# Weighted feature sums turned round, with seven products for eight in most steps

## The chip, the cores and the metric

The kernel runs on one core of one Trainium2 chip. The metric is the device time of one execution in microseconds (us), of which lower is better; the kernel before has a median of 2097.39 us over three runs.

## What is computed

`x` is 8192 x 256, `adj` is 8192 x 8192 of integers, and two weight matrices of 128 x 256 are given. The reference, cut to what matters:

```python
Qn = _cos_normalize(features @ Wq.T)
Kn = _cos_normalize(features @ Wk.T)
att = jnp.where(adj > 0, Kn @ Qn.T, NEG)
att = jax.nn.softmax(att, axis=1)
prop_fea = att @ features
adj_mask = (jnp.sum(adj, axis=1) > 0).astype(features.dtype)[:, None]
prop_fea = adj_mask * prop_fea + (1.0 - adj_mask) * features
x = _layernorm(x + 0.5 * prop_fea + 0.5 * features, axis=-1)
```

So each row of the result is a softmax-weighted sum of all 8192 feature rows, mixed with the row itself and normalised.

## The kernel before, in words

The 8192 output rows are cut into 16 blocks of 512 rows. Each block goes over all 8192 feature rows in 32 steps of 256, that is two tiles of 128. Every 32-bit number that meets TensorE is split into a high and a low half of 16 bits, and three of the four products of halves are kept. Block 0 also projects, normalises and splits the features, and prepares queries, keys and features for all later blocks.

One step (`n`, counted over all blocks) goes through four engines:

- TensorE, `scores(n)`: six matmuls of 512 columns into one half of `sc` (lines 699 to 701).
- ScalarE, `exps(n)`: exponentials of 128 x 1024 into `ex` (line 357). Then `high(n-1)`, the 16-bit copy `ph` (line 352), and `pack`, which turns a piece of the adjacency matrix into bytes (line 346).
- VectorE, `masks(n)`: exponentials times mask (line 471). Then `low(n-1)`, which leaves `pl = ex - ph` (line 477), and in every second step a transposition of the mask (line 462).
- TensorE, `weighted(n-3)`: the weighted sums of an earlier step, since `LAG` is 3. `ph` and `pl` are the operands that are loaded as weights, in pieces of 128 of the 512 output rows, and the features `xc` stream past: 512 columns (high and low halves side by side) for `ph`, 256 columns (high alone) for `pl`. The output rows are on the partitions of `acc`.

So the lines 732 and 733 stand eight times each in a step. Block 0 (`weighted_0`, lines 718 to 722) and block 15 (`joint_tile`, lines 743 to 745) have 24 matmuls of 256 columns in place of 8 of 512 and 8 of 256.

`ex`, `ph` and `pl` have four slots each (`EB`). The order on each engine is written out by hand, step by step, and the engines meet on semaphores that count steps: `scores_ready`, `exp_done`, `masked`, `hi_done`, `lo_done` and `av_done` (the weighted sums of a step are in). After a block its sums are copied out of `acc` by ScalarE (`copy_acc`, four copies, line 374), and VectorE makes the output rows of the block before from them during the first eight steps: `row_factors`, `row_x`, `row_prop`, `row_stats`, `row_moments`, `row_norm`. GpSimd takes the power -1/2 of the variance (line 313), and the DMA queue of SyncE stores the block.

The program of each engine is a loop over the blocks 2 to 14, which holds one turn of eight steps written out and an inner loop of three more turns over a second written-out turn; the blocks 1 and 15 are spelled out apart (`turns`).

Of the kernel before, what the change touches and what calls it, by code (L numbers as in the profile page):

```python
# [10 lines left out]
def adjacency_attention(nc, x, x_t, adj, w_t_q, w_t_k, out):  # L11

# [9 lines left out]
    N, D = x.shape  # L22
    H = w_t_q.shape[1]
    P = 128
# [13 lines left out]
    LAG = 3  # L38
    LAG_0 = 2
    AHEAD = 4  # L40
# [15 lines left out]
    with ctx:  # L56
# [7 lines left out]
        xc = sb("xc", [P, N // P, 2 * D], FP16)  # L64
# [31 lines left out]
        rstd = sb("rstd", [P, TB], FP32)  # L96

# [5 lines left out]

        acc = ctx.enter_context(nc.psum_tensor("acc", [P, TB, 512], FP32))
        sc = ctx.enter_context(nc.psum_tensor("sc", [P, 2, STEP, ROWS], FP32))

        acc_0 = acc[:, 0:2, :].rearrange("p a (t d) -> p (a t) d", d=D)
# [28 lines left out]
        FIN = 5 + 1 + 3 * TB + 7  # L136
# [3 lines left out]
        acc_ready, acc_copied = sem("acc_ready"), sem("acc_copied")  # L140
        last_sums, last_fin, last_x, last_x_done = sem("last_sums"), sem("last_fin"), sem("last_x"), sem("last_x_done")
# [9 lines left out]
        def turns(eng, turn, last_apart=False):  # L151

            ends = STEPS - TURN if last_apart else STEPS
            turn(1, 0)
            with_loop(eng, TURN, STEPS, TURN, lambda m: turn(1, m))

            def whole(i):
                turn(i, 0)
                with_loop(eng, TURN, STEPS, TURN, lambda m: turn(i, m))
            with_loop(eng, 2, BLOCKS - 1, 1, whole)  # L160
            turn(BLOCKS - 1, 0)
            with_loop(eng, TURN, ends, TURN, lambda m: turn(BLOCKS - 1, m))
            if last_apart:
                turn(BLOCKS - 1, ends)
# [14 lines left out]
        def _(sp):  # L179
# [75 lines left out]
            def later_block(i, first=0, more_k=True):  # L255
                for c0 in range(first, 8, 2):
# [6 lines left out]
                for c0 in range(8, CHUNKS, 2):  # L263
                    loads(i, c0)
# [9 lines left out]
        def _(pool):  # L274
# [6 lines left out]
            nc.gpsimd.memset(xc[:, :, DF:D], 1.0).then_inc(const_set, 1)  # L281
            nc.gpsimd.memset(xc[:, :, D + DF:2 * D], 0.0).then_inc(const_set, 1)
# [14 lines left out]
            def x_low(h):  # L297
                b, t = h // 2, 2 * (h % 2)
                pool.wait_ge(x_hi, h + 1)
                nc.gpsimd.tensor_tensor(xc[:, TB * b + t:TB * b + t + 2, D:D + DF], xs[b % 2][:, t:t + 2, 0:DF],  # L300
                                        xc[:, TB * b + t:TB * b + t + 2, 0:DF], ALU.subtract).then_inc(x_lo, 1)
# [9 lines left out]
            def rows_std(i):  # L311
                pool.wait_ge(fin, FIN * (i + 1))
                nc.gpsimd.tensor_tensor(rstd[:], var_e[:], minus_half[:], ALU.pow).then_inc(rstd_ready, 1)  # L313
            with_loop(pool, 0, BLOCKS - 1, 1, rows_std)
            for g in range(2):
                two = slice(2 * g, 2 * g + 2)
                pool.wait_ge(last_var, g + 1)
                nc.gpsimd.tensor_tensor(rstd[:, two], var_e[:, two], minus_half[:, two], ALU.pow).then_inc(last_rstd, 1)

        @block.scalar  # L320
        def _(act):
# [14 lines left out]
            def x_high(h):  # L336
                b, t = h // 2, 2 * (h % 2)
                act.wait_ge(x_diff, h + 1)
                nc.scalar.copy(xc[:, TB * b + t:TB * b + t + 2, 0:DF], xs[b % 2][:, t:t + 2, 0:DF]).then_inc(x_hi, 1)
# [20 lines left out]
            def copy_acc_0():  # L360

                for u in range(2):
                    act.wait_ge(k_stored[u], 16 * (BLOCKS // 2 - 1))
                act.wait_ge(av_done, STEPS)
                for a in range(2):
                    nc.scalar.copy(acc_s[:, 2 * a:2 * a + 2, 0:D], acc_0[:, 2 * a:2 * a + 2, :]).then_inc(acc_copied, 2)  # L366

            def copy_acc(i):
                for t in range(TB):
                    if t < TB - 1:  # L370
                        act.wait_ge(acc_ready, (TB - 1) * (i - 1) + t + 1)
                    else:
                        act.wait_ge(av_done, STEPS * (i + 1))
                    nc.scalar.copy(acc_s[:, t, :], acc[:, t, :]).then_inc(acc_copied, 1)
# [32 lines left out]
            def turn(i, m0):  # L407
                n0 = STEPS * i + m0
                for s in range(TURN):
                    n = n0 + s  # L410
                    exps(n, s)
                    high(n - 1, (s - 1) % EB)
# [6 lines left out]
                    if isinstance(m0, int) and m0 == 0 and s == LAG - 1:  # L419
                        if isinstance(i, int) and i == 1:  # L420
                            copy_acc_0()
                        else:
                            copy_acc(i - 1)
            turns(act, turn, last_apart=True)
            high(TOTAL - 1, (TOTAL - 1) % EB)
            act.wait_ge(x_loaded, LOAD * BLOCKS)
# [8 lines left out]
        def _(dve):  # L435
# [47 lines left out]
            def row_factors(i, halves=True):  # L483
                dve.wait_ge(acc_copied, TB * (i + 1))
                sums = acc_s[:, :, DF]
                nc.vector.tensor_scalar(half_m[:], sums, 0.0, 0.5, ALU.is_gt, ALU.mult).then_inc(fin, 1)
                nc.vector.tensor_scalar(r_max[:], sums, 1e-30, None, ALU.max).then_inc(fin, 1)
                dve.wait_ge(fin, chained(i, 2))
                nc.vector.tensor_scalar(x_fac[:], half_m[:], -1.0, 2.0, ALU.mult, ALU.add).then_inc(fin, 1)
                nc.vector.reciprocal(r_inv[:], r_max[:]).then_inc(fin, 1)  # L490
                dve.wait_ge(fin, chained(i, 4))
                last = nc.vector.tensor_tensor(r_half[:], r_inv[:], half_m[:], ALU.mult)
                if halves:
                    last.then_inc(fin, 1)

                    nc.vector.tensor_tensor(acc_s[:, :, 0:DF], acc_s[:, :, 0:DF], acc_s[:, :, D:D + DF], ALU.add)\
                      .then_inc(fin, 1)
                else:
                    last.then_inc(fin, 2)

            def row_x(i):
                dve.wait_ge(fin, chained(i, 6))
                dve.wait_ge(x_loaded, LOAD * (i + 1))
                dve.wait_ge(y_free, LOAD * (i + 1))
                if isinstance(i, int) and i == 0:

                    dve.wait_ge(x_lo, STEPS)
                for t in range(TB):
                    nc.vector.tensor_scalar(y[:, t, :], x_row[:, t, :], x_fac[:, t:t + 1], None, ALU.mult)\
                      .then_inc(fin, 1)  # L510

            def row_prop(i):
                for t in range(TB):
                    dve.wait_ge(fin, chained(i, 6 + t + 1))
                    nc.vector.scalar_tensor_tensor(y[:, t, 0:DF], acc_s[:, t, 0:DF], r_half[:, t:t + 1], y[:, t, 0:DF],
                                                   ALU.mult, ALU.add).then_inc(fin, 1)

            def row_stats(i):
                for t in range(TB):
                    dve.wait_ge(fin, chained(i, 6 + TB + t + 1))  # L520
                    nc.vector.bn_stats(stats[:, t, :], y[:, t, :]).then_inc(fin, 1)

            def row_moments(i):
                k = 6 + 3 * TB
                dve.wait_ge(fin, chained(i, k))
# [315 lines left out]
```

## Time and profile before

| what | value |
|---|---|
| median of three runs | 2097.39 us (2095.82 to 2097.72) |
| the profiled execution | 2096.97 us |
| its span, first to last instruction | 2095.2 us |
| TensorE matmuls | 2072.3 us busy, 12160 instructions |
| TensorE weight loads | 1212.9 us busy, beside the matmuls |
| VectorE | 1568.2 us busy |
| ScalarE | 1577.9 us busy |
| GpSimd | 135.4 us busy |
| granted TensorE clock, mean | 0.999 |

The profiled execution takes 1.8 us more than its span. Busy times of matmuls overlap (each is longer than the distance from its start to that of the next), so a length of TensorE work is read from starts, not from busy times. A row of the timeline gives the start, the length, the engine, the line and the operation, then the idle time before it and what ended that, in brackets.

### The profile page before, as it was taken

To read this page: it belongs to the slowest core of one execution; us is meant where nothing else is said; L and a number is where in the kernel's file an instruction comes from. 1 tells how busy PE (TensorE), PEld (TensorE's weight loads), DVE (VectorE), ACT (ScalarE), POOL (GpSimd) and SP (SyncE) were. 2 spreads that over 40 slices of the span, in tenths; PEclk is the share of its full clock that TensorE was granted. 3 is DMA by queue.
4 is the path that set the end of the run, shared out by engine and by line. 5 is a ranking of instruction groups with operands and counts; after the bars stand their busy time and mean duration, and the time that the engine had idled before them with its cause. 6 is when DMAs were issued, how large, how long until landed. Compare 5 with 4: busy or idle time off the path is not lost.

```text
span 2095.2 us, 38809 instructions
## 1 busy us (share of the span) xinstructions
PE 2072.3 (99%) x12160; PEld 1212.9 (58%) x12160; DVE 1568.2 (75%) x1915; ACT 1577.9 (75%) x1727; POOL 135.4 (6%) x123
## 2 busy tenths in 40 slices
PE   7999999999999999999999999999999999999998
PEld 5777555555555555555555555555555555555676
DVE  6888877768686776867768686776868677686776
ACT  6777777777777777777777777777777777777775
POOL 4455000000000000000000000000000000000000
PEclk9999999999999999999999999999999999999999
DMA  9777866767667676766767666676766767676673
GB/s 191 196 187 186 167 140 131 166 136 156 134 142 156 131 163 138 156 131 140 160 126 165 140 150 136 140 162 130 158 140 133 156 136 163 131 156 140 137 151 65
DMA packets 557398, 310.16 MB, mean 148 GB/s; under 512 B 20272, under 2 KB 545584, under 8 KB 557360
## 3 DMA queue, kind: packets, MB, share of 16 engines
q1 hardware_dynamic: 556624, 309.15, 68.7%
q10 hardware_dynamic: 736, 0.52, 0.1%
q8 instruction: 21, 0.34, 0.1%
q14 instruction: 17, 0.14, 0.0%
HBM read 297.53 MB, written 12.06 MB: 148 GB/s over the span
## 4 chain that ended last, share of the span: by engine, by line
PE 97%; DMA 1%; DVE 1%; issue 0%; ACT 0%; SPq 0%; POOL 0%; POOLq 0%; DVEq 0%; ACTq 0%
PE acc L732 37%; PE acc L733 19%; PE sc L701 10%; PE sc L700 10%; PE sc L699 10%; PE acc L674 3%; PE acc L744 1%; PE acc L743 1%; PE acc L745 1%; PE acc L718 1%; PE acc L722 1%; PE acc L720 1%; PE acc L686 1%; DMA k_split<-acc_s 0%; DMA raw<-adj 0%
## 5 line engine op out<-in xcount | busy, mean ns | idle before, releaser
L732 PE MATMUL acc<-xc,ph 128*128 (+1 forms) x3584 | 1189.0, 379 | 1.9 <-ACT acc_s L366 1.9
L471 DVE SCALAR_TENSOR_TENSOR ex<-mask,ex 128x1024 f32<-128x1024 int8 x512 | 646.2, 1262 | 480.7 <-ACT ex L357 478.8
L733 PE MATMUL acc<-xc,pl 128*128 (+1 forms) x3584 | 976.9, 273 | 0.0
L357 ACT ACTIVATE ex<-sc 128x1024 f32<-128x1024 f32 x512 | 524.7, 1025 | 461.1 <-PE sc L701 460.1
L477 DVE TENSOR_TENSOR pl<-ex,ph 128x1024 f16<-128x1024 f32 x512 | 624.8, 1220 | 0.0
L732 PEld LDWEIGHTS acc<-xc,ph 128*128 128x128 f16 x3584 | 350.6, 98 | 425.5 <-issue 2.3
L346 ACT ACTIVATE packed<-raw 128x1024 int8<-128x1024 int32 x512 | 542.5, 1060 | 1.7 <-DMA raw<-adj 1.7
L352 ACT CAST ph<-ex 128x1024 f16<-128x1024 f32 x512 | 531.7, 1038 | 0.4 <-DVE ex L471 0.4
L733 PEld LDWEIGHTS acc<-xc,pl 128*128 128x128 f16 x3584 | 350.7, 98 | 87.8
L699 PE MATMUL sc<-kk,qh 128*128 (+1 forms) x1024 | 388.1, 379 | 0.0
L700 PE MATMUL sc<-kk,qh 128*128 (+1 forms) x1024 | 388.1, 379 | 0.0
L701 PE MATMUL sc<-kk,ql 128*128 (+1 forms) x1024 | 388.1, 379 | 0.0
L462 DVE STREAM_TRANSPOSE mask<-packed 128x512 int32<-128x512 int32 x256 | 180.1, 703 | 0.8 <-ACT packed L346 0.8
L701 PEld LDWEIGHTS sc<-kk,ql 128*128 (+1 forms) x1024 | 100.2, 98 | 120.8
L699 PEld LDWEIGHTS sc<-kk,qh 128*128 (+1 forms) x1024 | 100.2, 98 | 114.0 <-DVE kk L456 0.2
L313 POOL TENSOR_TENSOR rstd<-var_e,minus_half 128x4 f32<-128x4 f32 x15 | 28.9, 1928 | 1747.1 <-DVE var_e L534 1747.1
L700 PEld LDWEIGHTS sc<-kk,qh 128*128 (+1 forms) x1024 | 100.2, 98 | 66.3
L674 PE MATMUL acc<-w_t,xt 128*128 128x256 f32 x256 | 63.9, 394 | 9.1 <-DMA w_t<-w_t_k 5.5
L718 PE MATMUL acc<-xc,ph 128*128 128x256 f16 x256 | 69.8, 273 | 0.7 <-DVE pl L477 0.6
L744 PE MATMUL acc<-xc,ph 128*128 (+1 forms) x256 | 69.8, 273 | 0.0
L722 PE MATMUL acc<-xc,pl 128*128 128x256 f16 x256 | 69.8, 273 | 0.0
L745 PE MATMUL acc<-xc,pl 128*128 (+1 forms) x256 | 69.8, 273 | 0.0
(75 smaller groups left out, 789.2 us busy)
## 6 DMA issues: line engine op xcount, KB each, us to landing
raw<-adj SPq DMA_DIRECT2D x1024, 256.0 KB, 4.6
x_row<-x SPq DMA_DIRECT2D x96, 128.0 KB, 3.7
xt<-x_t SPq DMA_DIRECT2D x15, 512.0 KB, 5.9
out<-y SPq DMA_DIRECT2D x60, 128.0 KB, 3.9
y<-x SPq DMA_DIRECT2D x32, 128.0 KB, 2.7
k_split<-acc_s SPq DMA_DIRECT2D x14, 256.0 KB, 5.3
kk<-k_split SPq DMA_DIRECT2D x14, 256.0 KB, 4.2
xt<-x_t SPq DMA_DIRECT2D x2, 256.0 KB, 4.1
```

The costliest lines, as they stand in the source:

```text
L346: nc.scalar.activation(packed[:, slot, g * part:g * (part + 1), :], raw[slot][:, g * part:g * (part + 1), :], ACT.Sign).then_inc(adj_packe ...
L352: nc.scalar.copy(ph[:, slot, :], ex[:, slot, :]).then_inc(hi_done, 1)
L357: nc.scalar.activation(ex[:, s % EB, :], sc[:, (s + 1) % 2].rearrange("p a n -> p (a n)"), ACT.Exp, scale=1.0 / SCALE ** 2).then_inc(exp_d ...
L462: nc.vector.transpose(mask[:, slot].rearrange("p r b -> p (r b)").bitcast(INT32), packed[:, slot].rearrange("p g w -> p (g w)").bitcast(IN ...
L471: nc.vector.scalar_tensor_tensor(both, mask[:, slot, :, STEP * pair:STEP * (pair + 1)].rearrange("p n a -> p a n"), 0.0, both, ALU.is_gt, ...
L477: nc.vector.tensor_tensor(pl[:, slot, :], ex[:, slot, :], ph[:, slot, :], ALU.subtract)\
L674: last = nc.tensor.matmul(qk_p(h)[:, 2 * H * j:2 * H * (j + 1)], xt[:, b % 2, d, at:at + P], w_t[:, d, :], start=(d == 0), stop=(d == DH - 1))
L699: nc.tensor.matmul(place, q_hi, k_hi, start=True, stop=False)
L700: nc.tensor.matmul(place, q_hi, k_lo, start=False, stop=False)
L701: last = nc.tensor.matmul(place, q_lo, k_hi, start=False, stop=True)
L732: nc.tensor.matmul(acc[:, t, :], ph[:, slot, cols], x_both, start=(first and u == 0), stop=False)
L733: last = nc.tensor.matmul(acc[:, t, 0:D], pl[:, slot, cols], x_hi_u, start=False, stop=(stop and u == STEP - 1))
```

## The change

The operands change places. The features become the loaded operand (128 x 128 pieces of `xh`, the high halves, and of `xl`, the low halves), and `ph` and `pl` stream past with 512 columns, one for each output row of the block. `acc` then holds features on the partitions and output rows along the columns, in two banks for the two halves `f` of the features. A plain step is 12 matmuls of 512 columns (`plain`).

In the steps 10 to 31 of the blocks 1 to 14 the product of high exponentials by low features is made otherwise. For one step it is a product of a 2 x 2 arrangement of blocks of features (two tiles, two feature halves) by a 2 x 2 arrangement of blocks of exponentials (two tiles, two halves of 256 output rows), eight products of 256 columns. `strassen` makes seven products of 256 columns instead, from sums and differences of the blocks. The feature sums `t_sum` are made once, by VectorE in the first eight steps of block 1 (`t_sums`, 16 bits). The sums of exponentials are made by VectorE for two steps at a time (`s_sums`: one subtraction of 1024 columns and two of 512, all 16-bit operands), into the room of `xt`. The other products of such a step (`direct`) are 8 matmuls of 512 columns. `strassen` comes one step later than `direct` (`LAG_S` is 4). Four of the seven products gather in banks 2 and 3 and are added to the sums in `add`, five additions of VectorE per block.

After each block the sums are turned back: `to_rows`, eight TensorE transpositions of 128 x 128 of 32 bits into `sc`, after `scores` of step 6 of the next block, and one ScalarE copy of 128 x 1024 (`copy_z`). The row work after it moves to steps 7 to 16, and `scale_x` and `norm_rows` (two tiles per step) go from VectorE to ScalarE. The block's four copies are split over two steps. In SyncE's queue the store of a block comes after adjacency chunk 11 instead of chunk 7. The loops over turns are gone: `turns` spells out all 32 steps of a block, in the loop over blocks 2 to 14 too. At the very end the last step's sums are copied, turned back by eight transpositions and then finished for all four row tiles together, where before tiles 0 and 1 were finished beside the matmuls of tiles 2 and 3.

```diff
+    LAG_S = 4
+    E_ROWS = 6
+    PLAIN = 10
...
-        def turns(eng, turn, last_apart=False):
-            ends = STEPS - TURN if last_apart else STEPS
-            turn(1, 0)
-            with_loop(eng, TURN, STEPS, TURN, lambda m: turn(1, m))
+        def turns(eng, turn):
             def whole(i):
-                turn(i, 0)
-                with_loop(eng, TURN, STEPS, TURN, lambda m: turn(i, m))
+                for m in range(0, STEPS, TURN):
+                    turn(i, m)
+            whole(1)
             with_loop(eng, 2, BLOCKS - 1, 1, whole)
...
+            def s_sums(i, n, e):
+                dve.wait_ge(av_done, n - 4)
+                dve.wait_ge(hi_done, n)
+                slot = (e - 2) % EB
+                pair = ph[:, slot:slot + 2, :].rearrange("p w (k c) -> p w k c", k=4)
+                a11, a12 = pair[:, :, 0, :], pair[:, :, 2, :]
+                s3_s1 = sums[:, slot // 2, :, 0:2, :]
+                s1, s2, s4 = [sums[:, slot // 2, :, k, :] for k in (1, 2, 3)]
+                nc.vector.tensor_tensor(s3_s1, pair[:, :, 0:2, :], pair[:, :, 1:4:2, :], ALU.subtract).then_inc(s_made, 1)
+                dve.wait_ge(s_made, made + 1)
+                nc.vector.tensor_tensor(s2, a11, s1, ALU.subtract).then_inc(s_made, 1)
+                dve.wait_ge(s_made, made + 2)
+                nc.vector.tensor_tensor(s4, a12, s2, ALU.subtract).then_inc(s_made, 1)
...
+            def strassen(i, n, m, first=False, last_step=False):
+                slot = m % EB
+                pe.wait_ge(s_made, SUMS * (PAIRS * (i - 1) + (m - PLAIN) // 2 + 1))
...
+                product(c11, b21, a12)
+                bank_0 = product(c21, t4, a22)
+                bank_1 = product(c12, b22, s4)
+                product(m1, b11, a11, first)
+                bank_2 = product(m6, t2, s2)
+                product(m5, t1, s1, first)
+                bank_3 = product(m7, t3, s3)
...
+                    if e == E_ROWS:
+                        if one:
+                            pe.wait_ge(acc_copied, TB)
+                        else:
+                            pe.wait_ge(c_added, ADDS * (i - 1))
+                        pe.wait_ge(exp_done, n)
+                        to_rows(0).then_inc(z_ready, 1)
...
+                    elif e < LAG:
+                        m = STEPS - LAG + e
+                        direct(n - LAG, m)
+                        strassen(i - 1, n - LAG_S, m - 1)
+                        if e == LAG - 1:
+                            strassen(i - 1, n - LAG, m, last_step=True)
+                    elif e < PLAIN + LAG or (isinstance(i, int) and i == BLOCKS - 1):
+                        plain(i, n - LAG, e - LAG)
                     else:
-                        weighted(n0 + s - LAG, STEP * m0 + STEP * (s - LAG), (s - LAG) % EB, False, False,
-                                 joint=(isinstance(i, int) and i == BLOCKS - 1))
+                        direct(n - LAG, e - LAG)
+                        if e >= PLAIN + LAG_S:
+                            strassen(i, n - LAG_S, e - LAG_S, first=(e == PLAIN + LAG_S))
+                    if e == E_ROWS:
+                        pe.wait_ge(z_copied, i)
```

How the instructions stand now is shown at three places.

TensorE, in a step of a middle block, from the scores into the weighted sums, before (`kk`, `qh`, `ql`: keys and queries; `xc`: features):

```order
L168 REGISTER_ALU
L699 MATMUL sc<-kk,qh 128x512
L700 MATMUL sc<-kk,qh 128x512
L701 MATMUL sc<-kk,ql 128x512
L699 MATMUL sc<-kk,qh 128x512
L700 MATMUL sc<-kk,qh 128x512
L701 MATMUL sc<-kk,ql 128x512
L732 MATMUL acc<-xc,ph 128x512
L733 MATMUL acc<-xc,pl 128x256
```

and with the change, from the last matmuls of `direct` through `strassen` (`xt` holds the sums of exponentials):

```order
L864 MATMUL acc<-ph,xh 128x512
L866 MATMUL acc<-pl,xh 128x512
L842 MATMUL acc<-ph,xl 128x256
L842 MATMUL acc<-ph,t_sum 128x256
L842 MATMUL acc<-xt,xl 128x256
L842 MATMUL acc<-ph,xl 128x256
L842 MATMUL acc<-xt,t_sum 128x256 x3
L190 REGISTER_ALU
L803 MATMUL sc<-kk,qh 128x512
```

Behind the six score matmuls stood eight pairs of 512 and 256 columns, and now stand four pairs of 512 and 512 and seven of 256.

VectorE, two steps of a middle block, before:

```order
L471 SCALAR_TENSOR_TENSOR ex<-mask,ex 128x1024
L477 TENSOR_TENSOR pl<-ex,ph 128x1024
L471 SCALAR_TENSOR_TENSOR ex<-mask,ex 128x1024
L477 TENSOR_TENSOR pl<-ex,ph 128x1024
L460 REGISTER_ALU
L462 STREAM_TRANSPOSE mask<-packed 128x512
```

and with the change, in the steps from 12 on:

```order
L531 SCALAR_TENSOR_TENSOR ex<-mask,ex 128x1024
L537 TENSOR_TENSOR pl<-ex,ph 128x1024
L575 TENSOR_TENSOR xt<-ph 128x2x512
L577 TENSOR_TENSOR xt<-ph,xt 128x2x256
L579 TENSOR_TENSOR xt<-ph,xt 128x2x256
L531 SCALAR_TENSOR_TENSOR ex<-mask,ex 128x1024
L537 TENSOR_TENSOR pl<-ex,ph 128x1024
L522 STREAM_TRANSPOSE mask<-packed 128x512
```

Three subtractions stand in every even step, the one without the mask's transposition.

TensorE, step 6 of a middle block with the change, where before the weighted sums followed the scores at once:

```order
L803 MATMUL sc<-kk,qh 128x512
L804 MATMUL sc<-kk,qh 128x512
L805 MATMUL sc<-kk,ql 128x512
L913 MATMUL sc<-ident,acc_s 128x128 x8
L880 MATMUL acc<-ph,xh 128x512
L882 MATMUL acc<-pl,xh 128x512
L884 MATMUL acc<-ph,xl 128x512
```

Eight transpositions stand between the scores and the weighted sums, once in a block.

## Rows read from the trace of the kernel before

**Rows 1.** The page: busy time by engine, and the granted clock in 40 slices.

```profile
PE 2072.3 (99%) x12160; PEld 1212.9 (58%) x12160; DVE 1568.2 (75%) x1915; ACT 1577.9 (75%) x1727; POOL 135.4 (6%) x123
...
PEclk9999999999999999999999999999999999999999
```

**Rows 2.** The page: the chain that ended last, by engine.

```profile
PE 97%; DMA 1%; DVE 1%; issue 0%; ACT 0%; SPq 0%; POOL 0%; POOLq 0%; DVEq 0%; ACTq 0%
```

**Rows 3.** Who waited for whom: us in total, times, the longest.

```profile
DVE ex L471 <- ACT ex L357: 478.8, 381, 3.0
ACT ex L357 <- PE sc L701: 460.1, 478, 2.0
...
PE acc L732 <- ACT acc_s L366: 1.9, 1, 1.9
```

**Rows 4.** Timeline of TensorE: one middle step, and a step 245 steps later.

```profile
1003.23 0.38 PE L699 MATMUL sc<-kk,qh 128*128 x1
...
1004.53 0.38 PE L732 MATMUL acc<-xc,ph 128*128 x1
...
1007.13 0.38 PE L699 MATMUL sc<-kk,qh 128*128 x1
...
1957.51 0.38 PE L699 MATMUL sc<-kk,qh 128*128 128x512 f16 x1
```

**Rows 5.** Timeline of TensorE in block 15: first of 24 sums, and the next step.

```profile
2060.55 0.27 PE L743 MATMUL acc<-xc,ph 128*128 x1
...
2063.17 0.38 PE L699 MATMUL sc<-kk,qh 128*128 128x512 f16 x1
```

**Rows 6.** Timeline of TensorE in block 0: four transpositions and what follows.

```profile
104.44 0.60 PE L686 MATMUL acc<-ident,acc_s 128*128 128x128 f32 x4
104.88 0.38 PE L699 MATMUL sc<-kk,qh 128*128 128x512 f16 x1
```

**Rows 7.** Timeline of VectorE, two steps of block 8.

```profile
1126.53 1.23 DVE L471 SCALAR_TENSOR_TENSOR ex<-mask,ex 128x1024 f32<-128x1024 int8 x1 [1.46 <-ACT ex L357]
1127.67 1.22 DVE L477 TENSOR_TENSOR pl<-ex,ph 128x1024 f16<-128x1024 f32 x1
...
1130.42 1.23 DVE L471 SCALAR_TENSOR_TENSOR ex<-mask,ex 128x1024 f32<-128x1024 int8 x1 [0.91 <-ACT ex L357]
```

**Rows 8.** Timeline of ScalarE in the same two steps.

```profile
1125.47 1.02 ACT L357 ACTIVATE ex<-sc 128x1024 f32<-128x1024 f32 x1 [0.90 <-PE sc L701]
...
1129.37 1.02 ACT L357 ACTIVATE ex<-sc 128x1024 f32<-128x1024 f32 x1 [0.98 <-PE sc L701]
```

**Rows 9.** Groups by line and form: busy us, mean ns of one, then idle before.

```profile
L477 DVE TENSOR_TENSOR pl<-ex,ph 128x1024 f16<-128x1024 f32 x512 | 624.8, 1220 | 0.0
...
L509 DVE TENSOR_SCALAR y<-x_row,x_fac 128x256 f32<-128x256 f32 x60 | 17.0, 346 | 0.0
...
L489 DVE TENSOR_SCALAR x_fac<-half_m 128x4 f32<-128x4 f32 x15 | 2.6, 170 | 0.5
...
L374 ACT COPY acc_s<-acc 128x512 f32<-128x512 f32 x56 | 28.5, 599 | 0.0
...
L313 POOL TENSOR_TENSOR rstd<-var_e,minus_half 128x4 f32<-128x4 f32 x15 | 28.9, 1928 | 1747.1 <-DVE var_e L534 1747.1
```

**Rows 10.** Timeline of all engines, from the last step's scores to the end.

```profile
2074.92 0.38 PE L699 MATMUL sc<-kk,qh 128*128 128x512 f16 x1
...
2082.96 0.16 DVE L603 TENSOR_SCALAR half_m<-acc 128x2 f32<-128x2 f32 x1 [1.88 <-PE acc L745]
...
2084.20 1.00 DVE L615 SCALAR_TENSOR_TENSOR y<-acc,r_half,y 128x255 f32<-128x255 f32 x2 [0.31 <-ACT y L430]
...
2091.50 0.74 DVE L638 TENSOR_SCALAR y<-y,mean,rstd 128x256 f32<-128x256 f32 x2 [0.34 <-POOL rstd L318]
```

**Rows 11.** DMA queues (packets, MB, share) and issues (KB, median us to landing).

```profile
q8 instruction: 21, 0.34, 0.1%
...
w_t<-w_t_q ACTq DMA_DIRECT2D x1, 128.0 KB, 2.3
```

More of the change, by code:

```diff
@@ L255, in later_block @@
             def later_block(i, first=0, more_k=True):
-                for c0 in range(first, 8, 2):
+                for c0 in range(first, 12, 2):
                     loads(i, c0)
@@ L262, in later_block @@
                     load_k(i + 1)
[L263 removed]
+                for c0 in range(12, CHUNKS, 2):
                     loads(i, c0)
@@ L312, in rows_std @@
                 pool.wait_ge(fin, FIN * (i + 1))
[L313 to L318, printed above, removed]
+                wait(pool, y_done, TB * i)
+                nc.gpsimd.tensor_tensor(rstd[:], var_e[:], minus_half[:], ALU.pow).then_inc(pow_done, 1)
+                pool.wait_ge(pow_done, i + 1)
+                nc.gpsimd.tensor_tensor(shift[:], mean[:], rstd[:], ALU.mult).then_inc(rstd_ready, 1)
+            rows_std(0)
+            with_loop(pool, 1, BLOCKS - 1, 1, rows_std)
+            pool.wait_ge(last_var, 1)
+            pool.wait_ge(y_done, TB * (BLOCKS - 1))
+            nc.gpsimd.tensor_tensor(rstd[:], var_e[:], minus_half[:], ALU.pow).then_inc(last_rstd, 1)
         @block.scalar
@@ L501, in row_x @@
[L501 to L515, printed above, removed]
+                dve.wait_ge(fin, chained(i, 3))
@@ L724, in weighted_0 @@
-                if t == TB - 1:
-                    last.then_inc(av_done, 1)
-            def weighted_tile(t, tile0, slot, first, stop):
-                for u in range(STEP):
-                    x_both = xc[:, bass.ds(tile0 + u, 1), :].rearrange("p a d -> p (a d)")
-                    x_hi_u = xc[:, bass.ds(tile0 + u, 1), 0:D].rearrange("p a d -> p (a d)")
-                    cols = slice(u * ROWS + P * t, u * ROWS + P * (t + 1))
-                    nc.tensor.matmul(acc[:, t, :], ph[:, slot, cols], x_both, start=(first and u == 0), stop=False)
-                    last = nc.tensor.matmul(acc[:, t, 0:D], pl[:, slot, cols], x_hi_u, start=False,
-                                            stop=(stop and u == STEP - 1))
-                return last
@@ L749, in weighted @@
-            def weighted(n, tile0, slot, first, last_step, i=None, joint=False):
+                        nc.tensor.matmul(acc[:, f, :], x_hi_f, ph[:, slot, cols], start=(n == 0 and u == 0), stop=False)
+                        nc.tensor.matmul(acc[:, f, :], x_hi_f, pl[:, slot, cols], start=False, stop=False)
+                        last = nc.tensor.matmul(acc[:, f, :], x_lo_f, ph[:, slot, cols], start=False, stop=end)
+                if 1 in halves:
+                    last.then_inc(av_done, 1)
@@ L765, in _, with to_rows @@
+            def to_rows(slot):
+                for f in range(2):
+                    for t in range(TB):
+                        last = nc.tensor.transpose(sc[:, slot].rearrange("p a (t d) -> p (a t) d", d=D)[:, t, P * f:P * (f + 1)],
+                                                   acc_s[:, f, P * t:P * (t + 1)], ident[:])
+                return last
             project(0)
@@ new lines, in turn @@
+                    if e == E_ROWS:
+                        pe.wait_ge(z_copied, i)
+            turns(pe, turn)
+            for n in range(TOTAL - LAG, TOTAL - 1):
+                plain(BLOCKS - 1, n, n % STEPS)
+            plain_last()
+            for f in range(2):
+                pe.wait_ge((last_copied, last_c)[f], 1)
+                for t in range(TB):
+                    last = nc.tensor.transpose(sc[:, 1].rearrange("p a (t d) -> p (a t) d", d=D)[:, t, P * f:P * (f + 1)],
+                                               acc_s[:, f, P * t:P * (t + 1)], ident[:])
```

354 lines of the change are left out of this document (224 added, 130 removed).

## Prediction

> **What bounds the kernel now.** I read the busy times first: TensorE is busy 99% of the span, its granted clock is full in every slice (the 2.4 GHz level), VectorE and ScalarE are at 75% [rows 1]. The chain that ended last is 97% TensorE [rows 2]. The waits say the same from the other side: VectorE waits for ScalarE's exponentials and ScalarE for TensorE's scores, 479 and 460 us in all, while TensorE waits for the others 1.9 us, once [rows 3]. So a step lasts as long as its matmuls. From 1003.23 to 1957.51 are 245 steps, 3.895 us each [rows 4]; that stretch holds seven block borders and every return of the loops, so neither costs TensorE anything. In a step, the six score matmuls take 1.30 us, 0.216 us per matmul of 512 columns, and the weighted sums the other 2.595 us [rows 4]. A stream of matmuls of 256 columns alone takes 2.62 us for 24, 0.109 us each [rows 5].
>
> **The cover of the others.** Over two steps VectorE idles 1.46 and 0.91 us, 2.37 us in all [rows 7]. Operations in a row also overlap: L477 starts 1.14 us after the start of a L471 of 1.23 us, so each takes some 0.08 us less room than its length [rows 7]. ScalarE idles 0.98 us in each step [rows 8].
>
> **The change part by part.**
>
> 1. *Seven products for eight.* 22 steps in each of 14 blocks make 308. A step's sums become 8 x 0.216 + 7 x 0.109 = 2.491 us, against 2.595: 0.104 less, **-32.0 us** [rows 4, 5]. The sizes are those of the listing, and the weights are loaded for each matmul as before.
> 2. *Operands turned round.* A plain step is 12 x 0.216 = 2.59 us, what it was: nothing in blocks 1 to 14. Blocks 0 and 15 had 24 matmuls of 256 columns, 2.62 us, and get the same 12: 0.03 x 64 steps = **-1.9 us** [rows 4, 5].
> 3. *Transpositions back.* Four take 0.44 us to the start of the next matmul, 0.11 each [rows 6]. Eight in each of 15 blocks stand in TensorE's own queue between scores and sums, so nothing hides them: 120 x 0.11 = **+13.2 us**.
> 4. *The end.* From the scores of the last step to the end are now 2095.2 - 2074.92 = 20.3 us [rows 10]. With the change: scores 1.30, four steps' sums 10.36, result 0.3; copy of the second bank on VectorE about 0.65, near ScalarE's 0.60 for 512 columns [rows 9]; two handovers 0.4; transpositions and their result 0.6; that is 13.6. From there to the first row sum as now 1.24, four row sums at 0.50, four statistics at 0.4, seven small operations 0.9, the power 1.9 [rows 9], four normalisations at 0.37, and 2.96 from the end of the last one [rows 10]: 25.7 in all, **+5.4 us**. With the power at half of that row, +4.5.
> 5. *Sums of exponentials on VectorE.* No row has an operation with 16-bit inputs alone. From above the price is that of L477, 1.22 us for 1024 columns; with the 0.17 us of a four-column operation as fixed part, 512 columns are 0.69, and the three 2.60 us per pair of steps [rows 9]. From below it is the one-input operation L509, 0.346 us for 256 columns, 0.70 ns per further column: 0.88 + 2 x 0.52 = 1.93 us [rows 9]. The room is 2.37, less 0.21 since two steps of TensorE get shorter, plus 3 x 0.08 of overlap: 2.4 us. I take the lower end, because L509 shows that the engine isn't tied to one column per 1.03 ns and these operands have half the bytes; then the sums cost TensorE nothing. The upper end is a rival. The Trainium skill ("VectorE: DVE Perf Modes", the perf-mode tier table) gives a two-input operation twice the rate when all its tensors are 16-bit with step 1 in SBUF, as they are here. By its rule I estimate 0.17 + 0.53 and twice 0.17 + 0.27, about 1.6 us per pair, and this term of the sum stays nothing. No row here shows that mode.
> 6. *Feature sums.* Eight operations of 1408 columns in the first eight steps of block 1, 1.2 to 1.6 us each, one per step against 0.91 or 1.46 us of idle time, once: 0 to 2 us, taken as 0, for the slots of the ring below take it up.
> 7. *Row work and additions.* The five additions (two of 256 columns, three of 512; about 3 us) lie in steps 3 and 4, the rest in 7, 9 to 11 and 13, at most about 1.6 us more in a step. VectorE loses four multiplications and four normalisations to ScalarE. ScalarE's extras are 1.0 to 1.2 us in steps 2, 3, 6, 8, 9, 15 and 16, against 0.98 idle in each [rows 8]. Cover: what `low` makes is used late. L477 ends at 1128.89; the matmuls that read it come two steps after the scores that freed the exponentials at 1125.47, at about 1133.1 [rows 7, 8]. So VectorE may be about 4 us late before TensorE waits, and about 3.8 for the products, since they read sums made two steps earlier. Taken as 0; if the cover goes, each us of lateness costs 14.
> 8. *Waits added on TensorE.* Behind `c_added`, `z_ready`/`z_copied` and `acc_copied` stand all later matmuls, so each counts in full. Step 2 now has both last products (4.5 us), so the first two copies, behind step 2's `pack`, end about 5.1 and 5.6 us after that step's start, wanted at 5.8 and 7.1. The copies of banks 2 and 3 end at about 10, the additions about 15.3, wanted at 17.5. `z_copied` (one copy of 1024 columns behind `exps(6)`) is there a us before the plain sums of step 6 end. All 0; the one wait of 1.9 us at block 1 stays [rows 3].
> 9. *Queue of SyncE.* The block's store, the next `x` rows and keys go behind chunk 11; they are wanted in the next block, over 10 steps away. Nothing.
>
> Sum: -32.0 - 1.9 + 13.2 + 5.4 = **-15.3 us**. The profiled execution took 2096.97 us, 0.4 below the median; 2096.97 - 15.3 = 2081.7, and with that 0.4, **2082 us**, 0.7% faster. A measurement of this kernel can tell about 0.2% (4 us) from no change.
>
> **The rivals.**
>
> - *VectorE at one column per ns.* At 2.60 us per pair it lacks 0.2 us per pair, 2.2 us over the 11 pairs of a block, and 0.7 more at step 13, where TensorE's step has no products and the moments are made. That is up to the cover of 3.8 us, some of it spent by then. Price 0 to 2.2 us x 14 = 31; taken at 1 per block: 2096 us. For: L477 is such an operation, and reads one 16-bit operand already. Against: it also reads 32 bits.
> - *Slower: the return of the block loop.* TensorE's loop over blocks now holds 32 written-out steps, 650 matmuls with their weight loads, where it held 16 with 352. If its queue can't keep so much of the program, each of 13 returns must fetch the start again, and nothing on TensorE goes on. The nearest row for such a fetch is the shortest landing of a load, 2.3 us [rows 11]: 13 x 2.3 = 30 us, 2112 us. It turns the result from 1.2 us per return on. Against: no return costs now [rows 4], and the whole program came in once, 0.34 MB in 21 packets [rows 11]; but that is with the short loop. The Trainium skill ("Runtime: NRT & Kernel Launch", Instruction fetch mechanics) says that a taken branch out of the fetched window waits for a DMA. It gives TensorE room for 2048 instructions, by which this body of some 1400 fits.
> - *A handoff comes late.* One of the margins of point 8 is off, most likely the chain copy, additions, transposition, copy across four engines, whose margin is about 2 us out of 17. Then TensorE stands still once per block: 0.5 to 2 us x 14, taken at 1: 2096 us. For: five hops at 0.1 to 0.2 us each are only estimated. Against: no step before showed a wait of that kind [rows 3].
> - *The saving isn't there.* If products of 256 columns cost more between matmuls of 512 than in a stream, 308 x 7 of them at 0.01 more are 22 us, 2104. The pairs of 512 and 256 of now, 2.595 us for eight, leave 0.108 for the short one [rows 4], so 3% is enough.
>
> **How the numbers follow.** Forecast 0.60 (2078 to 2087); VectorE at full price 0.13; loop return 0.10; late handoff 0.11; the last rival 0.03; the rest 0.03, of either sign. The range reaches from 2077 (an end 1 us cheaper, some more gained in waits) to 2101, over the two rivals near 2096, and leaves out the loop's 2112. Faster by over 0.2% (under 2093) is the forecast and 0.45 of each rival near 2096, and part of the rest: 0.75. Slower (over 2101.6) is the loop, the last rival and the upper ends of the others: 0.15. Within: 0.10.
>
> **What would show it.** In the changed profile: steps of about 3.79 us from step 14 of a block to the next border, and 3.89 in plain ones; the eight transpositions followed by a matmul 0.88 us later; L575 at about 0.7 us (its page's rate) up to 0.9, L577 and L579 at 0.4 to 0.5, where 1.2 and 0.7 would mean the full price; TensorE's waits still a few us in all; 25 to 26 us from the last scores to the end. A gap at each block border with "issue" as its cause would be the loop; waits for `xt`, `acc_s` or `pl` that come 13 or 14 times would be the other rivals. The prediction is wrong if TensorE is idle over 10 us more than before, or if a hybrid step is over 3.83 us.

## The result and the profile after

The changed kernel takes 2079.58 us in the median (2077.82 to 2082.16, four runs), against 2097.05 for the kernel before in the same comparison: a ratio of 0.9917, 95% interval 0.9905 to 0.9929. The forecast was 2082 in 2077 to 2101, faster. The profiled execution took 2078.50 us with a span of 2076.7, so the span got 18.5 us shorter; 15.3 were forecast. Medians are over the fast runs, which leaves out one run of experiment 7 that took 6168.63 us, three times as long as its other three, for a reason that nothing here shows.

The page after: busy time by engine, and the chain that ended last.

```profile
PE 2050.0 (99%) x10652; PEld 1068.4 (51%) x10652; DVE 1776.2 (86%) x2305; ACT 1643.1 (79%) x1863; POOL 138.6 (7%) x137
...
PE 90%; issue 4%; DVE 2%; DMA 1%; POOL 1%; ACT 1%; SPq 1%; POOLq 0%; ACTq 0%; DVEq 0%
```

TensorE is still what the time is made of. VectorE went from 75 to 86% [rows 1], and outside block 0 TensorE never waits for it. The 4% of "issue" are one piece of 71.79 us near the end, where the chain was followed through GpSimd's long idle time; TensorE works through that stretch, so it isn't a new wait. Who waited for whom says the same (us in total, times, the longest):

```profile
ACT ex L385 <- PE sc L805: 371.8, 448, 1.9
DVE ex L531 <- ACT ex L385: 222.3, 238, 2.2
...
PE acc L880 <- ACT acc_s L391: 2.1, 1, 2.1
```

VectorE's wait for exponentials halved against [rows 3]: its idle time was filled. TensorE's one wait at block 1 is 2.1 us, where it was 1.9.

TensorE's timeline after, a plain step and then the step with the transpositions:

```profile
962.27 0.38 PE L803 MATMUL sc<-kk,qh 128*128 x1
...
963.57 0.38 PE L880 MATMUL acc<-ph,xh 128*128 128x512 f16 x1
...
966.16 0.38 PE L803 MATMUL sc<-kk,qh 128*128 x1
...
970.04 0.38 PE L803 MATMUL sc<-kk,qh 128*128 x1
...
971.34 1.04 PE L913 MATMUL sc<-ident,acc_s 128*128 128x128 f32 x8
972.21 0.38 PE L880 MATMUL acc<-ph,xh 128*128 128x512 f16 x1
```

and a step with seven products (L864 belongs to `direct`, L842 to `strassen`):

```profile
1031.42 0.38 PE L803 MATMUL sc<-kk,qh 128*128 x1
...
1032.72 0.38 PE L864 MATMUL acc<-ph,xh 128*128 128x512 f16 x1
...
1034.44 0.27 PE L842 MATMUL acc<-ph,xl 128*128 128x256 f16 x1
...
1035.21 0.38 PE L803 MATMUL sc<-kk,qh 128*128 x1
```

A plain step is 3.885 us (970.04 - 962.27 is 7.77 for two), 0.010 less than the 3.895 of [rows 4]; a step with products is 3.79, of which the eight matmuls of 512 columns take 1.72 and the seven of 256 take 0.77, 0.11 each. More exactly it is 3.786: in the chain, the seven products of two steps that lie 19 steps apart start at 266.25 and 338.18. The transpositions take 0.87 us, 0.109 each, as in [rows 6].

The block can be read as a whole from the long pieces of the chain, since 14 products stand in a row once per block:

```profile
341.97 1.53 PE acc L842 x14
464.98 1.53 PE acc L842 x14
```

A block lasts 123.01 us, against 32 x 3.895 = 124.64 before. From 22 x 3.786 + 10 x 3.885 + 0.87 comes 123.01 too, so nothing else is in it, and in particular no idle time at the return of the loop. All 14 distances between the transpositions of one block and the next are 123.01 or 123.02 us.

VectorE, a pair of steps after, with the three subtractions in the even step:

```profile
1018.83 1.23 DVE L531 SCALAR_TENSOR_TENSOR ex<-mask,ex 128x1024 f32<-128x1024 int8 x1 [0.79 <-ACT ex L385]
1019.97 1.22 DVE L537 TENSOR_TENSOR pl<-ex,ph 128x1024 f16<-128x1024 f32 x1
1021.11 0.68 DVE L575 TENSOR_TENSOR xt<-ph 128x1024 f16<-128x1024 f16 x1
1021.82 0.43 DVE L577 TENSOR_TENSOR xt<-ph,xt 128x512 f16<-128x512 f16 x1
1022.28 0.42 DVE L579 TENSOR_TENSOR xt<-ph,xt 128x512 f16<-128x512 f16 x1
1022.63 1.22 DVE L531 SCALAR_TENSOR_TENSOR ex<-mask,ex 128x1024 f32<-128x1024 int8 x1
1023.76 1.22 DVE L537 TENSOR_TENSOR pl<-ex,ph 128x1024 f16<-128x1024 f32 x1
1024.90 0.70 DVE L522 STREAM_TRANSPOSE mask<-packed 128x512 int32<-128x512 int32 x1
1026.40 1.23 DVE L531 SCALAR_TENSOR_TENSOR ex<-mask,ex 128x1024 f32<-128x1024 int8 x1 [0.80 <-ACT ex L385]
```

The sums take 1.52 us of room per pair (1021.11 to 1022.63), and the idle time of 2.37 us per pair [rows 7] is down to 0.80, all of it in one place.

The end, after, on all engines:

```profile
2063.99 0.69 DVE L701 COPY acc_s<-acc 128x512 f32<-128x512 f32 x1 [5.69 <-PE acc L904]
2064.20 1.20 PE L984 MATMUL sc<-ident,acc_s 128*128 128x128 f32 x8 [0.24 <-ACT acc_s L485]
2065.43 0.16 DVE L715 TENSOR_SCALAR half_m<-sc 128x4 f32<-128x4 f32 x1 [0.75 <-PE sc L984]
...
2066.67 2.04 DVE L727 SCALAR_TENSOR_TENSOR y<-sc,r_half,y 128x255 f32<-128x255 f32 x4 [0.32 <-ACT y L490]
2068.74 1.41 DVE L732 BATCH_NORM_STATS2 stats<-y 128x6 f32<-128x256 f32 x4
...
2071.12 1.01 POOL L346 TENSOR_TENSOR rstd<-var_e,minus_half 128x4 f32<-128x4 f32 x1 [80.06 <-DVE var_e L745]
2072.24 1.38 DVE L750 TENSOR_SCALAR y<-y,mean,rstd 128x256 f32<-128x256 f32 x4 [1.20 <-POOL rstd L346]
```

The last scores start at 2052.14 (the same view), so the end takes 24.6 us against 20.3 [rows 10]: +4.3.

| term | forecast, us | measured, us | from |
|---|---|---|---|
| seven products in 308 steps | -32.0 | -33.6 | 3.895 to 3.786 |
| plain steps of blocks 1 to 14 (140) | 0 | -1.4 | 3.895 to 3.885 |
| blocks 0 and 15 | -1.9 | -0.9 | block 15: 29 steps, 3.915 to 3.885; block 0: 6.22 a step, before and after |
| 120 transpositions | +13.2 | +13.1 | 15 x 0.87 |
| the end | +5.4 | +4.3 | 20.3 to 24.6 |
| sum | -15.3 | -18.5 | and the spans differ by 18.5 |

### The profile page after: what moved, and what is told of

It reads as the page before. It is cut to its first block, busy times and chain, and to the rows that moved or that the text cites. A ratio compares the mean times of both kernels' runs of the same rounds, so it can differ in the third digit from the quotient of the medians.

```text
span 2076.7 us, 34260 instructions
## 1 busy us (share of the span) xinstructions
PE 2050.0 (99%) x10652; PEld 1068.4 (51%) x10652; DVE 1776.2 (86%) x2305; ACT 1643.1 (79%) x1863; POOL 138.6 (7%) x137
## 4 chain that ended last, share of the span: by engine, by line
PE 90%; issue 4%; DVE 2%; DMA 1%; POOL 1%; ACT 1%; SPq 1%; POOLq 0%; ACTq 0%; DVEq 0%
PE acc L864 13%; PE acc L866 13%; PE acc L842 11%; PE sc L805 10%; PE sc L804 10%; PE sc L803 10%; PE acc L880 6%; PE acc L884 6%; PE acc L882 6%; PE acc L778 2%; DVE ex L531 1%; PE acc L824 1%; PE acc L823 1%; PE acc L822 1%; POOL rn L309 1%
## 5 line engine op out<-in xcount | busy, mean ns | idle before, releaser
L866 PE MATMUL acc<-pl,xh 128*128 128x512 f16 x1232 | 466.9, 379 | 0.0
L864 PE MATMUL acc<-ph,xh 128*128 128x512 f16 x1232 | 466.9, 379 | 0.0
L880 PE MATMUL acc<-ph,xh 128*128 128x512 f16 x684 | 259.2, 379 | 2.1 <-ACT acc_s L391 2.1
L882 PE MATMUL acc<-pl,xh 128*128 128x512 f16 x684 | 259.2, 379 | 0.0
L884 PE MATMUL acc<-ph,xl 128*128 128x512 f16 x684 | 259.2, 379 | 0.0
L864 PEld LDWEIGHTS acc<-ph,xh 128*128 128x128 f16 x1232 | 120.5, 98 | 145.4
L866 PEld LDWEIGHTS acc<-pl,xh 128*128 128x128 f16 x1232 | 120.5, 98 | 145.4
L842 PE MATMUL acc<-ph,xl 128*128 128x256 f16 x616 | 167.9, 273 | 0.0
L805 PEld LDWEIGHTS sc<-kk,ql 128*128 128x128 f16 x1024 | 100.2, 98 | 120.8
L842 PE MATMUL acc<-xt,t_sum 128*128 128x256 f16 x924 | 151.2, 273 | 0.0
L804 PEld LDWEIGHTS sc<-kk,qh 128*128 128x128 f16 x1024 | 100.2, 98 | 86.3
L803 PEld LDWEIGHTS sc<-kk,qh 128*128 128x128 f16 x1024 | 100.2, 98 | 86.2 <-DVE kk L516 0.2
```

The costliest lines, as they stand in the source:

```text
L803: nc.tensor.matmul(place, q_hi, k_hi, start=True, stop=False)
L804: nc.tensor.matmul(place, q_hi, k_lo, start=False, stop=False)
L805: last = nc.tensor.matmul(place, q_lo, k_hi, start=False, stop=True)
L842: return nc.tensor.matmul(place, features, exps, start=start, stop=last_step, skip_group_check=True)
L864: nc.tensor.matmul(acc[:, f, :], x_hi_f, ph[:, slot, cols], start=False, stop=False, skip_group_check=True)
L866: nc.tensor.matmul(acc[:, f, :], x_hi_f, pl[:, slot, cols], start=False, stop=False, skip_group_check=True)
```

## Experiments

All are edits of the changed kernel. Its median of 2079.58 us is what they are held against; ratios are to the kernel before, run beside them.

**1. Only the turning.** Every step of blocks 1 to 14 plain, no products, no sums, no additions:

```diff
-                        direct(n - LAG, m)
-                        strassen(i - 1, n - LAG_S, m - 1)
-                        if e == LAG - 1:
-                            strassen(i - 1, n - LAG, m, last_step=True)
-                    elif e < PLAIN + LAG or (isinstance(i, int) and i == BLOCKS - 1):
-                        plain(i, n - LAG, e - LAG)
+                        plain(i - 1, n - LAG, m)
                     else:
-                        direct(n - LAG, e - LAG)
...
-                        if e >= PLAIN + LAG_S:
-                            strassen(i, n - LAG_S, e - LAG_S, first=(e == PLAIN + LAG_S))
+                        plain(i, n - LAG, e - LAG)
```

> The changed kernel with every step of blocks 1 to 14 made plain (12 matmuls of 512 columns), without the seven products, their sums on VectorE, the five additions and the copies of banks 2 and 3; the transpositions back, the row work on ScalarE, the unrolled loops and the new end stay. My theory (time is TensorE's columns): 308 steps cost 0.109 us more than in the changed kernel, the transpositions 13.0 and the end 4.3 stay, so 2079.6 + 33.5 = 2113 us, 0.8% slower than the kernel before. Rival (the gain came from somewhere else, such as the unrolled loops, the turned operands or the work moved to ScalarE): at or below the kernel before, 2097 or less.

Measured: 2109.26 us, ratio 1.0061 (1.0045 to 1.0078). The turning alone makes the kernel slower than before, by 12 us, and the products give back 29.7. The rival falls: with the loops, the operands' places and ScalarE's work as in the changed kernel, the time is above that of the kernel before. Of the missing 4 us of the expectation, 3.1 are a plain step that was not 3.895 but 3.885. In this kernel's chain the transpositions of two blocks stand 125.19 us apart, that is 32 x 3.885 + 0.87:

```profile
233.46 0.87 PE sc L904 x8
358.65 0.87 PE sc L904 x8
```

So against a plain turned step a product step saves 0.099 us, and turning itself 0.010, some 4.5 us over the 448 steps of blocks 1 to 14.

**2. The transpositions twice.**

```diff
+                        to_rows(0)
                         to_rows(0).then_inc(z_ready, 1)
```

> Only one edit: the eight transpositions back are issued twice in each of 15 blocks, into the same place. Theory (they stand in TensorE's queue with nothing beside them): 120 more at 0.109 us, +13.0 us, 2092.6 us. Rival (they lie in a wait that is there anyway, or the margin of the handover breaks): +0 to 3 us, or over 20.

Measured: 2093.06 us, ratio 0.9981 (0.9971 to 0.9991), +13.5 us. They are paid in full, and the handovers behind them bear 0.9 us more: the transpositions of two blocks stand 123.88 or 123.89 us apart, 0.87 more than in the changed kernel.

**3. Products in 26 steps.**

```diff
-    PLAIN = 10
+    PLAIN = 6
...
-        w_t = sb("w_t", [P, DH, 2 * H], FP32)
+        w_t = t_sum[:, 0:2].rearrange("p a k c -> p (a k c)").bitcast(FP32).rearrange("p (h n) -> p h n", h=DH)
...
+                    dve.wait_ge(projected, STEPS)
```

> Seven products in 26 steps instead of 22 (from step 6 on), room for the feature sums found by laying the projection weights into them. Theory: 56 more steps at -0.109 us, -6.1 us, 2073.5 us; VectorE gets two more triples of sums per block, in steps 8 and 10 beside the row work, is up to 2.5 us late and TensorE doesn't see it. Rival (VectorE's lateness reaches TensorE): a wait of TensorE for the sums or for pl at steps 10 to 14 of each block, and 2078 us or more.

Measured: 2074.01 us, ratio 0.9893 (0.9877 to 0.9910), the fastest of all. That is -5.6 us, or 56 x 0.099; the blocks are 122.61 or 122.62 us long, four times 0.099 less. TensorE has no wait in the view of waits beyond those of the changed kernel; VectorE's wait for exponentials falls from 222 to 176 us. The longer stretch of sums beside the row work is still covered.

**4. Two blocks per return of TensorE's loop.**

```diff
-            with_loop(eng, 2, BLOCKS - 1, 1, whole)
+            if pairs:
+                def both(i):
+                    whole(i)
+                    whole(i + 1)
+                with_loop(eng, 2, BLOCKS - 2, 2, both)
+                whole(BLOCKS - 2)
+            else:
+                with_loop(eng, 2, BLOCKS - 1, 1, whole)
...
-            turns(pe, turn)
+            turns(pe, turn, pairs=True)
```

> TensorE's loop over blocks 2 to 13 holds two blocks written out (64 steps, about 1300 matmuls with as many weight loads), block 14 apart; the other engines' programs are unchanged. Theory: the program is fetched in time whatever the length of the loop, 2079.6 us within 2. Rival (a loop longer than what TensorE's queue keeps must fetch again at each return; the Trainium skill, "Runtime: NRT & Kernel Launch", gives it room for 2048 instructions, and this loop has some 2700): 6 returns at 2 to 3 us, 2092 to 2098 us, idle time of TensorE at the return, and more instruction packets.

Measured: 2094.71 us, ratio 0.9987 (0.9977 to 0.9997), +15.1 us. My theory that the program arrives in time whatever the length of the loop is wrong. TensorE's timeline at a return:

```profile
576.22 0.49 PE L849 MATMUL acc<-xt,t_sum 128*128 128x256 f16 x3
578.94 0.39 PE L810 MATMUL sc<-kk,qh 128*128 128x512 f16 x1 [2.22 <-issue]
```

The chain has five such pieces, 1.99 to 2.22 us, at 576.72, 825.13, 1073.49, 1323.38 and 1571.56: six turns of the loop return five times. The instruction queue shows the fetching, here with 94 packets:

```profile
q8 instruction: 94, 1.54, 0.3%
```

against 23 packets in the changed kernel, 21 in the kernel before [rows 11]:

```profile
q8 instruction: 23, 0.38, 0.1%
```

Some of the 71 packets more must be the two further blocks that this program has written out. The rest, and the standing still at the returns, I read as the program being fetched again.

A return costs more than the gap. The distances between the transpositions of two blocks, 123.01 us elsewhere, are 125.41, 125.35, 126.87, 125.16 and 126.88 where a return lies between: 2.40, 2.34, 3.86, 2.15 and 3.87 us more, 14.6 in all, and the span is 14.2 us longer than that of the changed kernel. After the third and the fifth return the granted clock was at its lower level. Two matmuls after the third, and the row of that stretch (the stretch, its length, the busy time of each engine; then the granted clock, here 0.52, the DMA share and GB/s):

```profile
1075.81 0.63 PE L811 MATMUL sc<-kk,qh 128*128 128x512 f16 x1
1076.24 0.63 PE L812 MATMUL sc<-kk,ql 128*128 128x512 f16 x1
...
1075.50:1078.80 3.30, 3.30 (x8) 1.17 (x9) 0.00 (x0) 0.53 (x1) 0.00 (x0) 0.52 0.97 223
```

There 512 columns take 0.43 us and not 0.216. The 1.5 us by which these two returns are dearer are that clock. It fell after TensorE had stood still for 2.00 and 2.01 us; after the other three returns, with gaps of 1.99 to 2.22 us, it stayed full, so the length of the gap alone doesn't tell which.

So the mechanism of the loop rival exists, and the changed kernel's body of one block is on the safe side of it. The room that the Trainium skill gives TensorE ("Runtime: NRT & Kernel Launch", Instruction fetch mechanics: 2048 instructions) fits both cases: a body of some 1400 isn't fetched again, one of some 2700 is. The same section's window of two pages of 256 instructions, outside which a branch waits, doesn't fit: by it the body of 1400 would have been fetched again too.

**5. Dearer sums.** Two more 16-bit subtractions ahead of each triple, then three of 1024 columns:

```diff
+                spares = 2 * (PAIRS * (i - 1) + (e - 2 - PLAIN) // 2)
+                for k in range(2):
+                    wait(dve, spare_done, spares + k)
+                    if k < 1:
+                        nc.vector.tensor_tensor(spare[:], pair[:, :, 0:2, :], pair[:, :, 1:4:2, :], ALU.subtract)\
+                          .then_inc(spare_done, 1)
+                    else:
+                        nc.vector.tensor_tensor(spare[:, :, 0, :], a11, a12, ALU.subtract).then_inc(spare_done, 1)
```

> The changed kernel with two more 16-bit subtractions on VectorE ahead of each triple of sums (1024 and 512 columns, into a spare tile): 1.53 + 0.72 + 0.46 = 2.7 us per pair of steps, near the full price of the rival in the prediction (2.60). Theory (VectorE's lateness of up to about 3.8 us is covered): 0 to 1 us per block, 2080 to 2093 us. Rival (no cover, VectorE's excess counts in full): 0.3 us per pair and 0.7 at step 13, 4 us per block, 2136 us.

> Three more 16-bit subtractions of 1024 columns ahead of each triple: 1.53 + 3 x 0.72 = 3.7 us per pair. VectorE then lacks about 1.3 us per pair, 14 us per block, of which some 3.8 are covered: theory 10 us per block, 2079.6 + 140 = 2220 us. Rival (full count): 2275.

Measured: 2130.31 us, ratio 1.0162 (1.0145 to 1.0179), and 2294.22 us, ratio 1.0942 (1.0924 to 1.0961). The theory of a cover of 3.8 us falls in the first, where the rival of a full count was near. It cost 50.7 us, 3.6 per block; the second kernel 214.6, 15.3 per block. Its pairs of steps last 8.92 us on VectorE (1112.55 to 1121.47, the third sum of one pair to that of the next), an excess of 1.35 over TensorE's 7.57 that counts nearly in full. But both had a second difference: another instruction queue went from 20 to 80 packets, as VectorE's loop had grown by 22 and 33 subtractions. Here is what stands at a return of that loop in the first of them:

```profile
466.19 0.70 DVE L523 STREAM_TRANSPOSE mask<-packed 128x512 int32<-128x512 int32 x1
467.60 1.23 DVE L532 SCALAR_TENSOR_TENSOR ex<-mask,ex 128x1024 f32<-128x1024 int8 x1 [0.71 <-DVE mask L523]
```

From the transposition to the masks are 1.41 us. At the 12 returns of that loop this distance is 1.39 to 2.60 us; in the next experiment, with 20 packets, it is 0.74 at each.

**6. The full price with one instruction.** The same load in a single operation on 32-bit words:

```diff
+                words = ph[:, slot:slot + 2, :].bitcast(FP32)
+                nc.vector.tensor_tensor(spare[:], words, words, ALU.subtract).then_inc(spare_done, 1)
```

> One operation more on VectorE ahead of each triple of sums, as in odd_column, but with 32-bit inputs of 1024 columns, so at the rate of L477: some 1.14 us of room, 1.53 + 1.14 = 2.67 us per pair of steps, the load of sums_dearer_1 with one instruction less. There the instruction packets of the queue that serves VectorE's program rose from 20 to 80. Theory (VectorE's length per pair, 7.94 us against TensorE's 7.57, sets the time): the same as sums_dearer_1, 2125 to 2132 us. Rival (the program fetched again at each return did it): 2080 to 2100 us with 20 packets.

Measured: 2129.77 us, ratio 1.0157 (1.0140 to 1.0174), with 20 packets in that queue: VectorE's length alone makes the kernel this slow. That the time is the same as with the fetching is a coincidence. The dearer sums take 2.66 us of room per pair here and 2.58 there, where the pairs last 7.94 us (1043.67 to 1051.61) and not 8.01: some 11 us less over 154 pairs, against 11 us more at the 12 returns. Its timeline, from one even step to the next but one:

```profile
1043.88 1.22 DVE L532 SCALAR_TENSOR_TENSOR ex<-mask,ex 128x1024 f32<-128x1024 int8 x1
1045.02 1.22 DVE L538 TENSOR_TENSOR pl<-ex,ph 128x1024 f16<-128x1024 f32 x1
1046.16 1.22 DVE L578 TENSOR_TENSOR spare<-ph 128x1024 f16<-128x1024 f32 x1
1047.29 0.68 DVE L579 TENSOR_TENSOR xt<-ph 128x1024 f16<-128x1024 f16 x1
...
1048.82 1.22 DVE L532 SCALAR_TENSOR_TENSOR ex<-mask,ex 128x1024 f32<-128x1024 int8 x1
1049.95 1.22 DVE L538 TENSOR_TENSOR pl<-ex,ph 128x1024 f16<-128x1024 f32 x1
1051.09 0.70 DVE L523 STREAM_TRANSPOSE mask<-packed 128x512 int32<-128x512 int32 x1
1051.89 1.23 DVE L532 SCALAR_TENSOR_TENSOR ex<-mask,ex 128x1024 f32<-128x1024 int8 x1
```

That is 8.01 us per pair without an idle spot, against TensorE's 7.57. And who waited in this kernel (PEld is TensorE's loading of weights):

```profile
ACT ph L381 <- DVE ex L532: 228.4, 239, 1.8
...
PEld acc L868 <- ACT ph L381: 53.3, 98, 0.6
PEld acc L846 <- DVE xt L583: 44.8, 98, 0.5
...
PE acc L884 <- ACT acc_s L400: 9.9, 14, 0.8
```

Half of TensorE's waiting comes by way of ScalarE: its cast waits for the masked exponentials, 228 us in all (0.4 in the changed kernel). And the first plain sums of a block wait 0.7 us for the copies out of `acc` (last row), which come late too: the wait of the prediction's rival of a late handoff, here as a follower of VectorE's lateness.

**7. An odd column.** One more subtraction of 1024 columns, an input of which starts at an odd column:

```diff
+                nc.vector.tensor_tensor(spare[:], ph[:, slot:slot + 2, 1:2 * D + 1], ph[:, slot:slot + 2, 0:2 * D],
+                                        ALU.subtract).then_inc(spare_done, 1)
```

> One more 16-bit subtraction of 1024 columns ahead of each triple, one input of which starts at an odd column. If the double rate needs both inputs at a multiple of 4 bytes, as the Trainium skill has it ("VectorE: DVE Perf Modes", mode 2x_1P), it takes 1.22 us; otherwise 0.68. In both cases VectorE keeps up within its cover (2.7 or 2.2 us per pair): 2080 to 2093 us.

Measured: 2079.88 us, ratio 0.9919 (0.9900 to 0.9939). Its row, of all such operations (ns: shortest, median, longest):

```profile
L577 DVE TENSOR_TENSOR spare<-ph x154: 680/684/689, 262.1 to 1936.7; 128x1024 f16<-128x1024 f16 x154
```

684 ns, the same as with even columns: this one input didn't need to lie on 4 bytes. The Trainium skill ("VectorE: DVE Perf Modes", mode 2x_1P) asks for that alignment, and the measurement decides against it. A load of 2.13 us per pair (the fourth operation takes 0.61 of room beside the 1.52) costs nothing: all blocks are 123.01 or 123.02 us long, as in the changed kernel, though VectorE has no idle spot in most pairs. A load of 2.66 costs 50 us. The room lies between them. By the rows it is 2.22 us: these pairs last 7.48 us on VectorE without idle time, 0.09 under TensorE's 7.57.

## Why the prediction was right, point by point

- *What bounds the kernel.* Right. Experiment 1 against the changed kernel, and experiment 3, move the time by the columns that TensorE is spared, 0.099 us per step. Experiment 3 gives 0.099 x 56 to 0.1 us; experiment 1, which also drops additions and copies, 29.7 us where 308 x 0.099 is 30.5.
- *Point 1, seven products.* -32.0 forecast, -33.6 by the steps, of which 3.1 belong to the turning of point 2. The products of 256 columns take 0.109 us each between those of 512 too, so the last rival falls.
- *Point 2, operands turned round.* "Nothing" was 0.010 us per step: 12 matmuls of 512 columns in 3.885 - 1.30 = 2.585 us, where 16 of two widths took 2.595: 4.5 us over 448 steps, more than the 3.2 us between forecast and measured spans. It explains 3.1 of the 4 us by which experiment 1 came out below its expectation, and the 0.5 us by which experiment 3 gained less. In blocks 0 and 15 half of the 1.9 us came: block 15's steps fell from 3.915 to 3.885, but block 0's stayed at 6.22. It has the 12 matmuls too; why it gained nothing stays open.
- *Point 3, transpositions.* Right, to 0.1 us, and experiment 2 shows it by doubling them.
- *Point 4, the end.* +5.4 forecast, +4.3 measured. The mis-sized step is the power: 1.01 us instead of the 1.9 that the block loop's row had given; the rest of the list holds to a few tenths.
- *Point 5, the sums.* Free, as forecast, and for the reason given: 1.52 us per pair, where rows alone allowed 1.93 to 2.60. The room was put too large: 2.4 us, where experiment 7 leaves 2.22, since the masks behind the mask's transposition start 0.80 us after it where VectorE has no idle time, and not 0.63 (its length less 0.08). The sums stay free by either figure. The Trainium skill's rule, two columns per cycle for 16-bit operands ("VectorE: DVE Perf Modes", the tier table), from which I had estimated 1.6, agrees with the trace: 683 and 425 ns for 1024 and 512 columns.
- *Points 7 and 8, the covers.* No wait came, in the changed kernel or with four more product steps. But the cover of "about 4 us" that I derived is too large. At full price it let through 3.6 us per block. By the rows the excess in experiment 6 was 0.44 us per pair (8.01 less 7.57) and not the 0.2 of the rival, 4.8 us over 11 pairs, with 0.7 at step 13; so some 2 us were covered. The way through ScalarE's queue, which the derivation left out, takes half of TensorE's waits; what share of the missing cover it accounts for was not separated.
- *The rival of VectorE at full price.* Mis-sized where it mattered most: it was put at 2096 us (0 to 31 us more), and experiment 6 gives 2130 at 2.66 us per pair, clearly slower than before. The 0.06 us above the rival's 2.60 are 9 us over 154 pairs, so at 2.60 too it would be some 2120 by estimate. So the chance of 0.13 for it belonged wholly to "slower", and the range would not have held it. That the forecast took the right side of this rival rested on L509 and on the Trainium skill's rule, and not on a row with these operands. What decided the sign of this change was the rate of 16-bit subtractions on VectorE, which no row of the kernel before showed.
- *The rival of the loop.* A true mechanism at 2.15 to 3.87 us per return, where it was priced at 2.3; a lower clock behind the gap was not thought of. But one block of program is too short to set it off. The 13 turns of the loop also return 12 times and not 13.

## What to carry to other kernels

When idle time of a second engine is to pay for work saved on the first, the sum over one period of that engine decides: here, with four buffers between the engines, a load below the room of 2.22 us was free, and one 0.44 us above it cost two thirds of its excess. Other numbers of buffers were not tried. The one figure to nail down before such a change is the rate of the new operation in its own data types. And when loops are unrolled, the count of instruction packets in the profile tells whether the body still stays in place; a loop may be long, up to a length, at no cost, and behind that it pays once per return. Two runs that take the same time needn't do so for one reason: the load has to be read from each trace.

## What the runs showed of the hardware

- A 16-bit subtraction on VectorE takes 683 ns for 1024 columns and 425 for 512, where 32-bit inputs take 1218 for 1024; the rate stayed with one input at an odd column (684 ns).
- TensorE's loop of 32 written-out steps returns without a gap, one of 64 stands still for 1.99 to 2.22 us at each of five returns, with 71 instruction packets more in all.
- After two of these five gaps the granted clock was 0.52 and 0.55 over 3.3 us, and 512 columns took 0.43 us; after three it stayed full.
- VectorE's loop was fetched again too (20 to 80 packets) once it had 22 subtractions more. At its 12 returns the step from the mask's transposition to the masks took 1.39 to 2.60 us in place of 0.74.
- On VectorE the masks start 0.80 us after a transposition of the mask that stands right before them (L523 to L532 in most steps of experiments 6 and 7), where another operation starts 0.63 us after it.
- Twelve matmuls of 512 columns are 0.010 us shorter than eight of 512 with eight of 256.
